# Other items for the side work of the first attention in a two-layer transformer kernel

## The diff under test

Five constants of the first attention (the first entry of each pair) and one place in the table of VectorE's side work take other values. AV_OUT, until now one number for both attentions, becomes a pair.

```diff
-MAXIMA = (0, 1)
-GENERIC = ({4: "A"}, {5: "A", 7: "B"})
-CONTEXTS = (3, 3)
-NORM = (3, 3)
-AV_OUT = 1
+MAXIMA = (2, 1)
+GENERIC = ({0: "A"}, {5: "A", 7: "B"})
+CONTEXTS = (4, 3)
+NORM = (5, 3)
+AV_OUT = (2, 1)
...
-                    if p == AV_OUT and G > 0:
+                    if p == AV_OUT[l] and G > 0:
                         averages_out(G - 1)
...
-                    what = ({(GT - NG, 1): "best", (GT - NG, 4): "second", (GT - NG + 1, 1): "mask"} if l == 0 else
+                    what = ({(GT - NG, 1): "best", (GT - NG, 4): "second", (GT - NG, 5): "mask"} if l == 0 else
```

## The program it belongs to

```python
qkv = x @ Wqkv + bqkv
q, k, v = ...                      # (8, 512, 16, 8) each
scores = jnp.einsum('bthd,bshd->bhts', q, k * softmax_scale)
scores = scores + causal_mask      # -10000 above the diagonal
attention = jax.nn.softmax(scores, axis=-1)
context = jnp.einsum('bhts,bshd->bthd', attention, v)
out = context.reshape(B, S, E) @ Wout + bout
```

## Where the time went without the edit

| | before |
|---|---|
| median of 3 runs | 1332.29 us (1330.89 to 1337.84) |
| profiled execution, its own time | 1337.42 us |
| span of the profiled execution | 1335.5 us |
| granted TensorE clock, mean | 0.916 |
| TensorE busy | 1092.1 us (82%) |
| VectorE busy | 886.3 us (66%) |
| ScalarE busy | 764.5 us (57%) |
| GpSimd busy | 415.4 us (31%) |

### Its profile

The page is one execution under the profiler, slowest core; times in us unless marked ns, Lnnn a source line. Parts: engine busy times, 40 slices in busy tenths (PEclk is TensorE's granted clock), DMA queues, the critical chain, the costliest instruction groups (busy, mean ns, idle before and its releaser), DMA issues.

```text
span 1335.5 us, 23014 instructions
## 1 busy us (share of the span) xinstructions
PE 1092.1 (82%) x8386; PEld 460.4 (34%) x8386; DVE 886.3 (66%) x1414; ACT 764.5 (57%) x1102; POOL 415.4 (31%) x627
## 2 busy tenths in 40 slices
PE   3768888888779965578788888888888889999996
PEld 1423323333324434222222222222222212677764
DVE  4457757667746783867666776667676751577777
ACT  1136656656661124556467676767676746777765
POOL 2013323323330002102136444535335251044453
PEclk9569989989998975588799999999999989999999
DMA  6931241111000021100304122221214013122216
GB/s 159 195 42 57 24 36 56 57 57 57 1 2 0 0 79 32 32 1 7 97 17 129 47 79 65 56 80 48 87 43 121 11 52 110 53 71 67 71 53 191
DMA packets 95418, 81.66 MB, mean 61 GB/s; under 512 B 21072, under 2 KB 87888, under 8 KB 95312
## 3 DMA queue, kind: packets, MB, share of 16 engines
q1 hardware_dynamic: 76304, 70.12, 19.7%
q0 software_dynamic: 4352, 8.99, 2.0%
q10 hardware_dynamic: 14656, 1.11, 1.4%
HBM read 37.84 MB, written 33.69 MB: 54 GB/s over the span
## 4 chain that ended last, share of the span: by engine, by line
PE 55%; DVE 25%; ACT 6%; DMA 5%; issue 4%; POOL 3%; SPq 1%; ACTq 1%; DVEq 0%; POOLq 0%
DVE mx L1105 14%; PE av L1543 13%; PE ring L1509 5%; PE ring L1497 5%; PE ring L1633 4%; PE ring L1700 3%; DMA lp<-big 3%; PE ring L1461 3%; PE ring L1709 3%; PE misc L1405 3%; POOL big L600 2%; PE ring L1721 2%; PE av L1348 2%; DMA qst<-mrow 2%; ACT probs L834 2%
## 5 line engine op out<-in xcount | busy, mean ns | idle before, releaser
L1105 DVE TENSOR_REDUCE mx<-ring 128x2 f32<-128x1024 f32 (+2 forms) x448 | 500.5, 1144 | 185.2 <-PE ring L1461 183.1
L834 ACT ACTIVATE probs<-ring 128x1024 f32<-128x1024 f32 (+1 forms) x448 | 426.1, 962 | 282.9 <-PE ring L1509 165.1
L1497 PE MATMUL ring<-qst,kst 32*128 32x512 f16 (+3 forms) x1024 | 172.1, 356 | 116.3 <-DVE mx L1105 104.8
L1543 PE MATMUL av<-probs,wx 128*32 128x512 f32 (+3 forms) x2048 | 240.0, 554 | 3.6 <-ACT av_s L706 1.8
L512 POOL TENSOR_SCALAR_AFFINE_SELECT probs<-probs 128x256 f32<-128x256 f32 x256 | 101.4, 408 | 287.3 <-ACT probs L834 286.8
L1509 PE MATMUL ring<-lp,fold 128*64 128x512 f16 x1024 | 165.5, 404 | 15.1 <-DMA lp<-big 15.1
L1461 PE MATMUL ring<-kst,qst 32*128 32x128 f16 (+3 forms) x1408 | 171.4, 313 | 3.5 <-DVE mx L1105 3.3
L1461 PEld LDWEIGHTS ring<-kst,qst 32*128 32x128 f16 x1408 | 52.4, 95 | 159.6 <-issue 128.6
L1497 PEld LDWEIGHTS ring<-qst,kst 32*128 32x128 f16 x1024 | 43.3, 92 | 181.4 <-DVE mx L1105 159.4
L621 POOL DMA_INDIRECT routed_y<-pw,probs x72 | 69.7, 968 | 100.1 <-DVE pw L1297 97.7
L592 POOL TENSOR_TENSOR x<-x,big 128x128 f32<-128x128 f32 x32 | 14.6, 456 | 262.2 <-DVE big L1126 262.2
(11 more groups left out here) (213 smaller groups left out, 1555.6 us busy)
## 6 DMA issues: line engine op xcount, KB each, us to landing
qk_parts<-parts SPq DMA_DIRECT2D x48, 256.0 KB, 2.8
qst<-qk_parts SPq DMA_DIRECT2D x64, 128.0 KB, 2.6
kst<-qk_parts SPq DMA_DIRECT2D x64, 128.0 KB, 2.6
probs<-slot_rows SPq DMA_DIRECT2D x36, 130.0 KB
slot_rows<-w_rows SPq DMA_DIRECT2D x1, 4644.0 KB, 32.8
lp<-lp_hi SPq DMA_DIRECT2D x16, 256.0 KB, 3.5
lp<-big SPq DMA_DIRECT2D x16, 256.0 KB, 4.1
weight_halves<-big SPq DMA_DIRECT2D x8, 512.0 KB, 3.1
```

The source lines that it names most:

```text
L834: nc.scalar.activation(dst, src, ACT.Exp, scale=1.0 / (QK_SCALE * QK_SCALE)).then_inc(a["exp_ok"], 1)
L1105: vec.tensor_reduce(dst, src, AX.X, ALU.max).then_inc(a["m_ok"], 1)
L1497: return mm(pair[:, h, to], kst[rows[h], i, k], qst[rows[h], i, q], **flags)
L1543: mm(av[32 * j:32 * j + 32, q:q + width], vexp[:, b % 2, kb, HG * g + j, :], t[:, h, at:at + width], start=quad == 0, stop=quad == NI[l] / ...
```

## A guess before measuring

The prediction followed the chains of TensorE, busiest in the first attention, and ScalarE: 19 groups with a fill x 0.2 = 4 us, perhaps 0.5 us at the stage's end, no work removed, giving 1336 us, range 1325 to 1346.

## Measured

Run time went up by 1.8%.

| | before | changed |
|---|---|---|
| median | 1333.30 us (1330.89 to 1337.84, 4 runs) | 1359.28 us (1350.37 to 1364.19, 4 runs) |
| ratio, 95% interval | | 1.0183 [1.0123, 1.0243] |
| span of the profiled execution | 1335.5 us | 1357.7 us |
| granted clock, mean | 0.916 | 0.897 |
| TensorE busy | 1092.1 us | 1113.1 us |

The kernel became slower by 1.8%, some 24 us. From the last group's averages copy (398.94 us before, 422.98 us after) to the end the two profiles take 936.6 and 934.7 us, so all of it lies before that copy, in the first attention. VectorE's work is the same; TensorE's busy time grew by 21 us with the same 8386 matmuls, so they ran slower.

The account below looks back on a forecast made before the run.

Parts of the forecast that it names:

- The length of a group: First attention: 9.3 us as before in 12 groups without a fill, 9.8 against 9.6 in some 19 with one: 4 us.
- The wait for the copy: First attention's weighting: averages copy ends 2.1 us later without a fill, wait about 0.9 us; about 1 us with one.
- The waits that were to fall away: TensorE in the first attention: the 0.4 us waits for item 3's scores and for the projection disappear.
- The shift that was counted as free: Shift into the queries: issued some 3 us later, about 4 us remain to the next group, so counted as nothing.
- The way to the other side: Fill at item 0 uses TensorE's maxima waits, a third of 28.6 us goes, weighting hardly waits: about 1322 us; faster 0.24.

## Looking back

### Why the prediction was wrong

The forecast was 1336 us (1325 to 1346), 4 us more than before; measured were 1359.

**The cause, outright.** ScalarE copies the weighted averages out of a PSUM bank before TensorE may open the next accumulation (a weighting of the values) in it. The first attention runs in 32 groups of six items, and the change has ScalarE do this one item later, behind one more exponential. TensorE then waited for the copy: 14.6 us from 84 to 412 us, 1.8 before. With the copy put back and all other moves kept the kernel took 1330.3 us against 1359.3 (0.9956 of the kernel before); with the late copy alone, in the kernel before, it took 1356.6 us (1.0144). Against the kernel before most of the changed kernel's loss shows as clock: from 84 to 424 us TensorE was at 1.2 GHz, the lower of its two levels, for some 102 us against 48 before. Of the 24 us lost, about 19 are the clock: four extra transposes per group in front of the copy, work added and the wait for the copy kept, brought the time from 1357.7 to 1338.2 us and the clock of the stage from 0.87 to 0.94. Against the kernel with the copy put back the shares are others: of those 29 us some 18 are longer groups at full clock (39.0 against 36.7 us over four groups, an estimate from the groups' periods), and the rest goes with the clock (21 and 19 stretches at 1.2 GHz against 15).

**The length of a group: nearly right.** The prediction followed the chains of TensorE and ScalarE and gave 9.8 us to a group with a fill (side work of TensorE, such as the projection of later queries) and 9.3 to one without, from 9.6 and 9.3. At full clock they took 9.91 (9.57 before) and 9.21 (9.32 before). So 19 x 0.34 us, less about 0.1 for each of the others, is some 5 us, where the prediction said 4. That they lie so close is in part luck, as two errors inside the sum offset each other. The next two points are these.

**The wait for the copy: right in kind, too large in size.** 0.9 to 1 us was forecast in every group. At full clock the rows show 0.91 in a group with the values' fill, 0.59 in one without a fill and 0.25 in most of those with a query or key fill; in all 14.6 us over 24 waits.

**The waits that were to fall away: half right.** The 0.4 us before the projections went. The waits of the scores for maxima reductions did not: a full-clock group with a query or key fill held 1.05 us of them, 0.44 before, and one without a fill 1.0, 1.95 before.

**The step that failed: the sum had no term for the clock.** It went on as though TensorE ran on at the speed it had; the stage's clock was 0.93 before. The forecast itself exchanged waits for maxima against a wait in another place, in a group whose TensorE is busy for most of its time, and never asked what that does to the clock. In the changed kernel a group into which one stretch at the lower level fell took 10.97 us instead of 9.92, so each costs about 1 us; 12 more stretches (21 against 9), several of them double, are the missing 15 to 20 us. Without that term the sum comes near: with the clock restored by the extra transposes the kernel is 1.0038 [1.0005, 1.0071] of before, 5 us, and the forecast was +4.

The Trainium skill describes such a case in "TensorE: Matmul & The Clock Gate", section "A second HAM failure mode: psum-queue depth-cycling": in a kernel that cycled through PSUM banks, idle times of TensorE between groups of matmuls were short but frequent enough to make the clock go back and forth. The traces agree in that the clock of the changed kernel fell 21 times though its waits for the copy were mostly 0.25 to 0.91 us. But the falls did not follow that wait: 9 stretches with 17.7 us of it in the kernel with the late copy alone, 15 with 2.7 us in the changed kernel with the copy put back.

**The shift that was counted as free: a small miss.** The turned maxima are written into the queries by a small DMA, the shift, and it was said to have 4 us to spare. That holds in most groups. In group 8 ScalarE starts a DMA of one 4-byte index per slot, and in both kernels the shift for group 9 is issued soon after it and lands late: before, issued at 160.29 us, it released TensorE at 170.67 after a wait of 3.1 us; in the changed kernel, issued at 166.17 us, at 177.60 after 4.0 us. In the other kernels with the moved maxima the wait was 4.9 to 6.7 us. That is 1 to 4 us, once.

**The way to the other side.** The prediction named as the way to a faster kernel, at 1322 us, that a third of the 28.6 us of waits for maxima goes and that the weighting hardly waits for the copy. Between 100 and 370 us those waits did fall to 20.6 us, in fewer groups, but the weighting waited. With the copy put back it did not wait, and groups became about 0.3 us shorter at full clock on the mean, but the kernel gained only 6 us (1330.3): clock (15 stretches against 9) and shift took the rest.

What stays open: what makes the clock fall. The other moves alone, without the wait, brought 15 stretches against 9; with the late copy added there were 21 and 19; the late copy in the order before brought none and was paid for with longer groups (10.20 us against 9.57). The length of TensorE's wait for the copy does not explain this.

### What to carry to other kernels

When an order of work is changed on an engine that is nearly full, compare the period of one iteration at full clock and the number of falls of the clock separately: here the first cost 5 us and the second 19. A small copy on another engine that opens an accumulation belongs as early as its data allows, ahead of the wide exponential and not behind it; the place of one copy of 0.6 us decided 29 us. Where the clock falls often, a few matmuls that nobody reads, put ahead of a wait that can't be avoided, can pay for themselves, as four transposes per group did here (19 us). Whether they do must be measured, for the group must not grow longer by them.

### What the runs showed of the hardware

- Added work made the kernel faster: 0, 2 and 4 extra transposes of 128 columns per group gave 1359.3 and 1357.7, 1349.6, and 1338.2 us, with 21 and 19, 16 and 9 stretches at 1.2 GHz, while a group with a fill at full clock stayed at 9.91 to 9.95 us. The step to 2 alone is within the intervals of the runs; that to 4 is clear of them.
- The count of the falls differed little between two executions of the changed kernel (21 and 19) and much between orders of the same work (9 before, 15 with the moves and the copy early, 21 with all of it).
- A kernel can wait more and keep its clock: with the late copy alone TensorE waited 17.7 us for the copy and was busy 272.5 of 340 us at a clock of 0.92; in the changed kernel it waited 14.6 us and was busy 286.3 at 0.85.
- While a DMA of 9232 packets with 0.04 MB in all was under way on ScalarE's queue, a DMA of 4 KB on another queue took long: the shift issued at 166.17 us released TensorE only at 177.60, and in the kernel before the one issued at 160.29 at 170.67. That the one delays the other is read from their times; no run left the first one out.
